# A causal convolution of four taps, spread over GpSimd, VectorE and ScalarE in another way

**Profile.** One profiled execution on the slowest core, in us unless ns is written; L12 is line 12 of the kernel. 1 busy time (PEld: TensorE's weight loads), 2 busy tenths in 40 slices (PEclk: granted clock), 3 DMA queues, 4 the chain that ended last, 5 costly groups with the idle time before them and its releaser, 6 DMA issues.

```text
span 1551.1 us, 23691 instructions
## 1 busy us (share of the span) xinstructions
PE 1347.4 (87%) x8128; PEld 732.7 (47%) x8128; DVE 1207.2 (78%) x1755; ACT 1025.0 (66%) x1732; POOL 916.1 (59%) x476
## 2 busy tenths in 40 slices
PE   6786888687589889989988889999999999999987
PEld 2245677232133333333333455555555655555553
DVE  2895444378899999999995788888888888888862
ACT  4463344588545655555553788888889888888863
POOL 0357234002699999999982566555665565566540
PEclk9786899899899999999998999999999999999999
DMA  3401211101344334345531211111202121211100
GB/s 106 126 14 35 62 54 40 58 24 36 90 109 106 98 101 115 101 127 155 170 93 23 49 42 35 26 44 28 48 16 49 29 49 29 48 42 35 35 22 28
DMA packets 68188, 96.89 MB, mean 62 GB/s; under 512 B 13754, under 2 KB 28516, under 8 KB 67812
## 3 DMA queue, kind: packets, MB, share of 16 engines
q1 hardware_dynamic: 64612, 90.11, 21.9%
q0 software_dynamic: 2304, 4.74, 0.9%
q10 hardware_dynamic: 1152, 0.53, 0.1%
HBM read 63.86 MB, written 8.41 MB: 47 GB/s over the span
## 4 chain that ended last, share of the span: by engine, by line
PE 43%; DVE 16%; ACT 11%; issue 6%; POOL 2%; DMA 0%; DVEq 0%; ACTq 0%; SPq 0%; POOLq 0%
DVE ssm_state L1658 8%; PE at_two L1979 7%; PE glu_bank L1915 5%; DVE ssm_seen L1667 5%; PE at_one L2075 5%; ACT home_dt L2184 4%; PE glu_bank L1896 4%; PE ssm_bank L1340 4%; PE at_two L1957 4%; PE at_two L2009 3%; PE at_one L1987 3%; PE glu_bank L1941 2%; PE ssm_bank L1374 2%; POOL ssm_dbu L1559 2%; PE ssm_bank L1383 1%
## 5 line engine op out<-in xcount | busy, mean ns | idle before, releaser
L2194 POOL TENSOR_TENSOR at_direct<-at_direct,home_u 128x1024 f32<-128x1024 f32 x64 | 151.1, 2361 | 276.0 <-DVE home_u L2285 276.0
L1559 POOL TENSOR_TENSOR ssm_dbu<-ssm_dtu,ssm_b_all 128x1024 f32<-128x1024 f32 x128 | 298.5, 2363 | 23.8 <-DMA ssm_b_all<-ssm_b_rows 20.4
L1488 ACT ACTIVATE ssm_bank<-home_dt,ssm_decay 128x512 f32<-128x512 f32 x256 | 175.0, 691 | 155.9 <-DVE ssm_state L1658 154.2
L1340 PE MATMUL ssm_bank<-ssm_seen,ident 128*128 128x512 f32 x512 | 250.5, 614 | 30.3 <-DVE ssm_seen L1667 21.6
L1340 PEld LDWEIGHTS ssm_bank<-ssm_seen,ident 128*128 128x128 f32 x512 | 96.1, 194 | 152.8 <-issue 93.0
L1658 DVE TENSOR_TENSOR_SCAN ssm_state<-ssm_bank,ssm_carry,ssm_dbu 128x512 f32<-128x512 f32 x128 | 155.5, 1270 | 0.7 <-POOL ssm_dbu L1559 0.7
L1658 DVE TENSOR_TENSOR_SCAN ssm_state<-ssm_bank,ssm_dbu 128x512 f32<-128x512 f32 x128 | 147.6, 1206 | 4.1 <-POOL ssm_dbu L1559 2.9
L1979 PE MATMUL at_two<-home_u,at_hs 128*128 128x512 f32 x256 | 126.5, 617 | 7.6 <-ACT at_kT L2122 5.5
L2199 POOL TENSOR_TENSOR home_z<-home_z,at_inv 128x1024 f32<-128x1024 f32 x64 | 121.6, 1900 | 18.7 <-DVE at_inv L2296 18.7
L2322 DVE TENSOR_REDUCE at_peak<-at_scores 128x8 f32<-128x1024 f32 x64 | 78.2, 1223 | 62.3 <-PE at_scores L2042 51.0
L2205 POOL TENSOR_TENSOR at_direct<-at_direct,at_rnorm 128x1024 f32<-128x1024 f32 x64 | 122.0, 1906 | 0.2
(11 more groups left out here) (270 smaller groups left out, 3152.8 us busy)
## 6 DMA issues: line engine op xcount, KB each, us to landing
ssm_b_all<-ssm_b_rows SPq DMA_DIRECT2D x128, 256.0 KB, 3.4
at_v_mix<-at_v SPq DMA_DIRECT2D x112, 128.0 KB, 2.4
ssm_c_all<-ssm_b_rows SPq DMA_DIRECT2D x40, 256.0 KB, 3.6
at_hs<-branch SPq DMA_DIRECT2D x64, 128.0 KB, 2.3
moe_w<-in_moe_w SPq DMA_DIRECT2D x16, 256.0 KB, 6.0
home_z<-moe_to_experts SPq DMA_DIRECT2D x36, 64.5 KB, 1.8
x<-in_x SPq DMA_DIRECT2D x8, 256.0 KB, 3.5
branch<-moe_from_experts SPq DMA_DIRECT2D x8, 256.0 KB, 4.2
```

Source lines behind the costliest of these rows:

```text
L1340: last = nc.tensor.matmul(bank[Y0 + half][:], ident[:], seen[:, n % 2, half], start=n == 0, stop=n == STATES - 1)
L1488: nc.scalar.activation(bank[DA0 + half][:], chunk_of(dt[:, half], t), ACT.Exp, scale=decay[:, half, n:n + 1]).then_inc(r[f"da{half}"], 1)
L1559: nc.gpsimd.tensor_tensor(dbu[:, i % RING], dtu[:, t % 2], b_all[:, i % B_RING:i % B_RING + 1, :].broadcast_to([P, 2, CH]), ALU.mult).then ...
L2194: nc.gpsimd.tensor_tensor(direct[:, n % TURNED], direct[:, n % TURNED], crossed[n % 2], ALU.add).then_inc(s["added"], 1)
```

**Starting point.**

| what | before |
|---|---|
| time, median of 3 runs | 1536.86 us (1533.64, 1536.86, 1536.92) |
| profiled execution, span | 1551.1 us |
| granted TensorE clock, mean over the span | 0.958 |
| busy share PE / DVE / ACT / POOL | 87% / 78% / 66% / 59% |
| stretch 320 to 355 us, busy PE / DVE / ACT / POOL | 29.19 / 33.68 / 34.76 / 0.00 us of 35 |

**Computes.**

```python
xz = jnp.einsum('bld,ed->ble', x, in_proj_w)
u, z = jnp.split(xz, 2, axis=-1)
u_t = jnp.transpose(u, (0, 2, 1))
conv = lax.conv_general_dilated(u_t, conv_w[:, None, :], (1,), [(D_CONV - 1, 0)],
                                dimension_numbers=('NCH', 'OIH', 'NCH'), feature_group_count=D_INNER)
u = jax.nn.silu(jnp.transpose(conv + conv_b[None, :, None], (0, 2, 1)))
dbc = jnp.einsum('bld,ed->ble', u, x_proj_w)
dt, Bm, Cm = jnp.split(dbc, [DT_RANK, DT_RANK + D_STATE], axis=-1)
...
y = y * jax.nn.silu(z)
```

**Modification.** GpSimd forms the product of the oldest tap from `raw` and writes it to `conv`; VectorE adds the three others, oldest first; the bias is handed to the SiLU activation. ScalarE's write of the newest tap from PSUM goes. GpSimd waits for what ScalarE waited for (`raw` of this chunk, `u` of the chunk two before), and VectorE's wait is on the same semaphore as before.

```diff
 @block.scalar
-                    act.wait_ge(s["u"], freed(t))
-                    for half in range(2):
-                        last = nc.scalar.activation(conv[:, k, half], bank[4 * k + half][:], ACT.Identity,
-                                                    scale=conv_w[:, half, 3:4], bias=conv_b[:, half:half + 1])
-                    last.then_inc(s["tap"], 1)
...
                     for half in range(2):
-                        last = nc.scalar.activation(u[:, half, cols(t - 1)], conv[:, 1 - k, half], ACT.Silu)
+                        last = nc.scalar.activation(u[:, half, cols(t - 1)], conv[:, 1 - k, half], ACT.Silu,
+                                                    bias=conv_b[:, half:half + 1])
                     last.then_inc(s["u"], 1)
...
 @block.gpsimd
+            pool.sem_inc(s["tap"], PRIME)
+            for t in range(2 * SEQS):
+                pool.wait_ge(s["raw"], done(t))
+                pool.wait_ge(s["u"], freed(t))
+                for half in range(2):
+                    last = nc.gpsimd.tensor_scalar(conv[:, t % 2, half], raw[t % 2][:, half, 0:CH],
+                                                   conv_w[:, half, 0:1], None, ALU.mult)
+                last.then_inc(s["tap"], 1)
             increments(0)
...
 @block.vector
                     dve.wait_ge(s["tap"], done(t))
-                    for tap, finished in ((2, "conv0"), (1, "conv1"), (0, "conv")):
+                    for tap, finished in ((1, "conv0"), (2, "conv1"), (3, "conv")):
                         for half in range(2):
                             at = raw[k][:, half, tap:tap + CH]
                             last = nc.vector.scalar_tensor_tensor(conv[:, k, half], at,
                                                                   conv_w[:, half, tap:tap + 1],
                                                                   conv[:, k, half], ALU.mult, ALU.add)
                         last.then_inc(s[finished], 1)
-                        if tap:
+                        if tap < 3:
                             dve.wait_ge(s[finished], done(t))
```

More of the change, by code:

```diff
@@ L1406, in _ @@
         def _(act):
-            for name in "raw tap z u low hi size small dtlog".split():
+            for name in "raw z u low hi size small dtlog".split():
                 act.sem_inc(s[name], PRIME)
```

**Estimate beforehand.** VectorE alone was to set the convolution's pace; 12.6 us of stops in seven chunks and some 0.5 us for the first product gave 1536.9 + 13 = 1550 us, predicted as 1549.5 us, range 1537 to 1558.

**Outcome.** Change in run time: +0.64%.

| what | before | after |
|---|---|---|
| time, median of 6 runs each | 1536.82 us (1533.64 to 1540.51) | 1549.09 us (1543.10 to 1550.84) |
| ratio of the runs, 95% interval | 1 | 1.0064 [1.0051, 1.0078] |
| profiled execution, time and span | span 1551.1 us | 1544.72 us, span 1542.9 us |
| granted TensorE clock, mean over the span | 0.958 | 0.955 |

What follows compares the result with a forecast made beforehand.

Steps and rivals of the forecast that it cites:

- ScalarE's relief brings nothing: Convolution stage: the 12.3 us tap taken off ScalarE is off the path; the best expected of it is nothing.
- GpSimd's products slow VectorE's taps: Convolution: VectorE's taps read `raw` and `conv`, both in SBUF, so GpSimd's products stand in their way; slower 0.80.
- each product stops VectorE for its own length: Convolution, seven chunks: two GpSimd products of likeliest 0.9 us each cost VectorE 1.8 us a chunk, 12.6 us.
- the products are in time: Convolution: GpSimd's two products a chunk can run while VectorE works on the chunk before.
- The exposed first product: Ahead of VectorE's start in the convolution: the first product costs some 0.5 us more than ScalarE's tap did.

**Why the prediction was right in its time and wrong in two of its steps.**

The forecast was 1549.5 us, in a range from 1537 to 1558; the changed kernel took 1549.09 us. The time came out as said; the sum behind it did not. The main cause is GpSimd's product of the oldest tap, which lengthens VectorE's taps and comes too late for some: the kernel with the bias part of the change alone took 1.0007 [0.9994, 1.0020] of the time before, the kernel before with GpSimd forming the same products for nobody 1.0041 [1.0026, 1.0056], the whole change 1.0064 [1.0051, 1.0078]. A tap here is one VectorE instruction of the convolution, 0.75 us alone.

- **That ScalarE's relief brings nothing: right.** It was forecast because VectorE's six instructions a chunk stay and VectorE was already full. In the changed kernel ScalarE waits 17.6 us for VectorE in the convolution, and no tap came earlier. No run takes the tap off ScalarE without giving one to GpSimd.
- **That GpSimd's products slow VectorE's taps, both of whose tensor inputs lie in SBUF: right in kind.** With the same products formed for nobody, beside an otherwise unchanged kernel, the taps took 40.02 us in place of 34.07 us. The Trainium skill says so too, in "SBUF — State Buffer", section "Who interferes with whom": a VectorE instruction with two SBUF inputs contends with a GpSimd instruction that reads SBUF. The trace agrees (taps of 0.75 us become 1.06 us and more).
- **That each product stops VectorE for its own length, 14 products of 0.9 us or 12.6 us: the step that failed.** A product took 1.56 us alone and 1.78 us beside a tap, but stopped VectorE for 0.34 to 0.40 us: 3.7 us over 11 products in the changed kernel, 5.1 us over 14 with four slots for `raw` and `conv` in place of two, 5.95 us over 15 when nobody read them. Each lengthened tap ended 0.33 us before its product did. The row behind the step was of a two-input GpSimd instruction, which had lengthened a VectorE instruction by 2.73 - 0.69 = 2.04 us where it takes 2.36 us itself. The product has one input and behaves otherwise: with the product written in two-input form, each stopped VectorE for 0.72 us although it took only 1.03 us alone, and all 14 lengthened taps ended 0.55 us after their product. "SBUF — State Buffer" in the Trainium skill, section "SBUF: two separate sides", says that whichever of the two starts first gets the shared pair of ports for the whole instruction and the other fully blocks. The trace agrees for the two-input form (a tap from 315.34 to 316.86 us beside a product that ended at 316.32 us). For the one-input form it doesn't: a product ran from 317.89 to 319.67 us, and a tap that began after it, at 318.28 us, was done at 319.34 us; the measurement decides.
- **That the products are in time: the second step that failed.** They were not before chunks 2, 4 and 6, three waits of 1.47 us, 4.4 us in all. A product can start only when `raw` (ScalarE's copy of its input to SBUF) is written for its chunk, which comes after `u` of two chunks before. From the end of chunk 0 to the end of the product for chunk 2 it took 6.0 us, of which the two products are 3.54 us; VectorE had only chunk 1 in between. Every second chunk pays, because after a wait VectorE is late enough for the next product: the products for chunk 3 end at 321.43 us, and VectorE comes to that chunk at 321.69 us. With four slots in place of two and `u` written two chunks behind, the trace has no such wait; of the 4.4 us, 1.4 us came back as longer taps. That kernel took 1.0049 [1.0032, 1.0066] of the time before, an interval that overlaps the changed kernel's, so the 4.4 us rest on the traces.
- **The exposed first product: right in kind, too small.** 0.5 us was forecast; VectorE's first tap came 4.34 us after the first copy of `raw` in place of 2.45 us, 1.9 us later. The product was priced at 0.9 us and took 1.56 us.

The sum that holds is 1.9 + 4.4 + 3.7 = 10.0 us by the traces, beside 9.8 us by the ratio of the runs and 12.3 us between their medians; the forecast had 13 us. A stop that was priced too high (12.6 us for 3.7 us) made up for waits that were left out and a product that was priced too low; so the nearness to 1549.5 us is luck in good part. Why the one-input product lets a tap finish ahead of it and the two-input one doesn't, no run here shows: only that the stop depends on the form of GpSimd's instruction.

**What to carry to other kernels.**

Taking work from an engine that isn't the one in front gives nothing; here VectorE had 34.07 us of taps without a gap, so relief for ScalarE had nothing to shorten. GpSimd is no free third engine beside a VectorE that is full and reads two tensors in SBUF: its product cost 0.4 us of VectorE's time even when nobody used the result. When an instruction moves to a slower engine, follow the ring once round (result, consumer, slot freed, next input, this engine again) and compare it with the work that the consumer has in the meantime, not with the consumer's mean pace.

**What the runs showed of the hardware that was not expected.**

GpSimd's multiplication of 128x512 f32 by one number for each partition took 1.56 us alone, longer than its multiplication of two tensors with the weight broadcast, 1.03 us. The quicker form is the worse neighbour: it stopped VectorE's taps for 0.72 us each, the slower one for 0.34 to 0.40 us. Beside the two-input form a lengthened tap always ended after the product (0.55 us, 14 of 14), beside the one-input form always before it (0.33 us, 40 of 40 in three kernels). Delays go both ways: beside a tap the one-input product grew from 1.56 to 1.78 us and as much as 2.13 us, the two-input one from 1.03 to as much as 1.49 us. "GPSIMD Engine Reference" in the Trainium skill puts VectorE at roughly twice GpSimd's speed for elementwise work, in its opening; here VectorE's multiplication of 128x512 f32 by a number for each partition took 0.48 us, so for this form it was 3.2 times.
